# Decoder layer on one core: batch 1's v projection moved to steps 4 to 6, its q selections to steps 10 and 12

**Profiler page.** One profiled execution on the slowest core, in us unless ns is written; L12 is line 12 of the kernel. 1 busy time (PEld: TensorE's weight loads), 2 busy tenths in 40 slices (PEclk: granted clock), 3 DMA queues, 4 the chain that ended last, 5 costly groups with the idle time before them and its releaser, 6 DMA issues.

```text
span 120.0 us, 2670 instructions
## 1 busy us (share of the span) xinstructions
PE 111.8 (93%) x972; PEld 84.9 (71%) x972; DVE 91.9 (77%) x194; ACT 73.7 (61%) x161; POOL 51.2 (43%) x105
## 2 busy tenths in 40 slices
PE   5998899899999999999999999999999999999920
PEld 5965565576555545555555577999999999999920
DVE  6599969867778998988944357975996799965672
ACT  0967568587789998988787563445465524645200
POOL 7852260708988959568502000222433204422211
PEclk9999999999999999999999999999999999999997
DMA  1847698000000000000000000000000000100001
GB/s 38 251 149 280 172 425 347 12 0 0 0 5 5 0 0 5 0 0 0 5 0 0 0 5 0 0 0 5 0 0 0 3 0 8 44 0 0 5 0 44
DMA packets 2877, 5.43 MB, mean 45 GB/s; under 512 B 432, under 2 KB 2224, under 8 KB 2480
## 3 DMA queue, kind: packets, MB, share of 16 engines
q1 hardware_dynamic: 2000, 4.40, 10.3%
q10 hardware_dynamic: 864, 0.85, 2.2%
HBM read 4.99 MB, written 0.26 MB: 44 GB/s over the span
## 4 chain that ended last, share of the span: by engine, by line
PE 80%; issue 5%; DVE 5%; DMA 4%; ACT 2%; POOL 1%; POOLq 1%; SPq 0%; DVEq 0%
PE ring L1163 21%; PE o_bank L1087 15%; PE e_bank L1180 11%; PE ring L1029 9%; PE e_bank L1063 8%; DMA flip_sb<-x_flip_dram 4%; PE e_bank L946 2%; PE e_bank L1072 2%; PE e_bank L951 2%; DVE junk L680 1%; PE e_bank L947 1%; PE e_bank L1075 1%; PE e_bank L1124 1%; PE e_bank L929 1%; PE e_bank L1107 1%
## 5 line engine op out<-in xcount | busy, mean ns | idle before, releaser
L879 DVE TENSOR_REDUCE neg_max<-ring 128x2 f32<-128x1024 f32 x32 | 38.0, 1222 | 6.4 <-PE ring L1029 6.3
L516 ACT ACTIVATE probs<-e_bank 128x512 f32<-128x512 f32 x64 | 34.2, 596 | 8.1 <-PE e_bank L1063 7.5
L409 POOL TENSOR_TENSOR x<-x,scaled 128x256 f32<-128x256 f32 x14 | 10.4, 743 | 30.3 <-ACT scaled L560 17.9
L1087 PE MATMUL o_bank<-probs,v_aug 128*32 128x256 f32 x256 | 20.2, 391 | 0.0
L1063 PE MATMUL e_bank<-q_max,k_band 32*128 32x256 f32 x128 | 19.0, 326 | 0.3 <-ACT q_max L507 0.3
L1180 PE MATMUL e_bank<-wd_sb,ctx_sb 128*128 128x128 f32 x140 | 18.3, 274 | 0.0
L1180 PEld LDWEIGHTS e_bank<-wd_sb,ctx_sb 128*128 128x128 f32 x140 | 17.0, 191 | 0.0
L1029 PE MATMUL ring<-k_band,q_band 32*128 32x512 f32 x64 | 15.9, 493 | 0.3 <-ACT k_band L451 0.2
L821 DVE SCALAR_TENSOR_TENSOR silu<-tanh_sb,ring 128x512 f32<-128x512 f32 x18 | 12.3, 685 | 4.7 <-ACT tanh_sb L544 4.5
L829 DVE TENSOR_TENSOR ctx_sb<-ring,silu 128x512 f32<-128x512 f32 x18 | 12.5, 692 | 3.6 <-PE e_bank L1180 3.2
L560 ACT ACTIVATE scaled<-e_bank,weight 128x128 f32<-128x128 f32 x24 | 7.5, 365 | 11.8 <-PE e_bank L1180 11.8
(11 more groups left out here) (168 smaller groups left out, 200.7 us busy)
## 6 DMA issues: line engine op xcount, KB each, us to landing
wg_sb<-w_gate_dram SPq DMA_DIRECT2D x1, 1152.0 KB, 5.0
wu_sb<-w_up_dram SPq DMA_DIRECT2D x1, 1152.0 KB, 9.0
wd_sb<-w_down_dram SPq DMA_DIRECT2D x1, 1152.0 KB, 11.3
ctx_sb<-ctx_t_dram ACTq DMA_DIRECT2D x2, 256.0 KB, 5.4
flip_sb<-x_flip_dram SPq DMA_DIRECT2D x2, 128.0 KB, 5.2
x_sb<-x_rows_dram ACTq DMA_DIRECT2D x1, 128.0 KB, 4.2
x_sb<-x_rows_dram SPq DMA_DIRECT2D x1, 128.0 KB, 5.1
out_dram<-x SPq DMA_DIRECT2D x1, 128.0 KB, 1.8
```

What stands on the lines that cost most here:

```text
L409: nc.gpsimd.tensor_tensor(x2_b, x2_b, scaled[:, m % 2, :], ALU.add).then_inc(added, 1)
L516: nc.scalar.activation(probs[:, w % 3, 2 * jp + half, :, :], src[:, :].rearrange("p (c t) -> p c t", c=2), ACT.Exp, scale=SCALE).then_inc( ...
L879: nc.vector.tensor_reduce(neg_max[:, g, t, 2 * jp:2 * jp + 2], ring[n % 2][:, :, :], AX.X, ALU.max, negate=True).then_inc(maxima, 1)
L1087: last = nc.tensor.matmul(o_bank[32 * j:32 * j + 32, 0:T], v_aug[:, b, 2 * cp + cc, 4 * I_OF[s] + j, :], probs[:, w % 3, j, cc, :], start= ...
```

**Old kernel.**

| what | before |
|---|---|
| median of 3 runs (lowest to highest) | 121.56 us (121.53 to 121.62) |
| profiled execution, its own time | 121.71 us |
| span of the profiled execution | 120.0 us |
| TensorE matmuls, busy | 111.8 us (93%) |
| VectorE busy | 91.9 us (77%) |
| ScalarE busy | 73.7 us (61%) |
| GpSimd busy | 51.2 us (43%) |
| chain that ended last, share of TensorE | 80% |
| mean granted TensorE clock | 0.995 |

**Task.**

```python
x = layernorm(x + mixture_of_depths_rows(x))        # x1 in the kernel
q = einsum('btd,hdk->bhtk', x, Wq) + bq             # 16 heads of width 8
k = einsum('bsd,hdk->bhsk', ctx, Wk) + bk
v = einsum('bsd,hdk->bhsk', ctx, Wv) + bv
weights = softmax(einsum('bhtk,bhsk->bhts', q, k) / sqrt(8))
h = einsum('bhts,bhsk->bhtk', weights, v)
x = layernorm(x + (h @ Wo + bo))
x = layernorm(x + shared_expert(x) + sum_of_top_2_of_8_experts(x))
```

**Modification.** In step 0 the four products of batch 1 with wv go away, and so do the two copies of `v_of(1)` on ScalarE behind them. One product comes to step 4, one to step 5 and two to step 6; the two copies come to step 7. The constant products in front of the k selections of steps 4 and 5 (one each) and those into `o_bank` in steps 6 and 7 (two each) go, and one comes in front of the q projection of step 7. The wait for v moves from step 6 to the first `p_v`. The two q selections of batch 1 (four matmuls and one copy each) move from step 9 to 10 and from step 14 to 12.

```diff
 SIDE = {... 6: (("x1T", 1),), 7: (("q1", 0),), 8: (("q0", 3),),
-        9: (("q1s", 0),), 14: (("q1s", 1),)}
+        10: (("q1s", 0),), 12: (("q1s", 1),)}
-FILLED = (6, 7)
+V1_AT = {4: (0,), 5: (1,), 6: (2, 3)}
@@ scalar
-                if n == 0:
+                if n == max(V1_AT) + 1:
                     v_of(1)
@@ tensor, p_v
-                if w % 4 == 0 and w and cc == 0:
-                    pe.wait_ge(o_moved, w // 4)
+                if w % 4 == 0 and cc == 0:
+                    if w:
+                        pe.wait_ge(o_moved, w // 4)
+                    else:
+                        pe.wait_ge(v_ready, 2)
@@ tensor, side
                 if kind in ("k0", "k1"):
-                    if n > 3:
-                        keep_busy(dst, 1)
                     last = k_select_into(dst[:, :], int(kind == "k1"), i)
                 elif kind == "q1":
+                    keep_busy(dst, 1)
                     last = q_proj_into(dst, 1)
@@ tensor, steps
-                if n == 0:
-                    v_proj(1, range(SC))
+                if n in V1_AT:
+                    v_proj(1, V1_AT[n])
-                if n in FILLED:
-                    if n == FILLED[0]:
-                        pe.wait_ge(v_ready, 2)
-                    keep_busy(o_bank, 2)
```

More of the change, by code:

```diff
@@ L57 @@
 SIDE = {0: (("k0", 1),), 1: (("k0", 2),), 2: (("k0", 3), ("k1", 0)), 3: (("q0", 1), ("k1", 1)), 4: (("q0", 2), ("k1", 2)),
-        5: (("k1", 3),), 6: (("x1T", 1),), 7: (("q1", 0),), 8: (("q0", 3),), 9: (("q1s", 0),), 14: (("q1s", 1),)}
+        5: (("k1", 3),), 6: (("x1T", 1),), 7: (("q1", 0),), 8: (("q0", 3),), 10: (("q1s", 0),), 12: (("q1s", 1),)}
 STATS_1 = 2
-FILLED = (6, 7)
+V1_AT = {4: (0,), 5: (1,), 6: (2, 3)}
 CHAIN = ("oT", "hT", "attn", "x2T", "router")
```

**After the run.** Faster: a run takes 0.65% less time than it did.

The changed kernel takes 120.67 us (median of 5, 120.60 to 121.15) against 121.53 us of the kernel before beside it (121.48 to 121.62). The ratio is 0.9935, with a 95% interval of 0.9919 to 0.9952: 0.86 us less. The span of the profiled execution is 118.9 us, TensorE's matmuls are busy for 110.3 us. Times are of executions with a mean granted clock of 0.986 or more, unless a lower clock is given with them.

A forecast was written before the change was run, and what follows sets the result against it. The prediction took TensorE to bound the kernel almost throughout from step 0 to the end of attention. Savings of 0.89 + 0.22 = 1.11 us less 0.3 gave 0.8 us: 121.56 to 120.75 us, between 120.2 and 121.4.

The forecast's parts named there:

- The four v products of step 0 are 0.89 us of the chain: Step 0: batch 1's four v products lie on the chain of waits, so removing them saves 0.89 us on TensorE.
- In steps 4 to 6 they replace constant products one for one: no cost there: Steps 4 to 6: v products take the places of constant products, a pair costing 0.45 us, so nothing is added.
- Step 7 loses one constant product, 0.22 us less: Step 7: two constant products go and one comes, counted as 0.22 us saved on TensorE.
- almost throughout: Step 0 to the end of attention: TensorE is nearly always the chain, so matmul time removed should reach the end.
- About 0.3 us is given back, because the q selections filled a wait for GpSimd in step 9: Step 9: without the selections TensorE waits for GpSimd; roughly 0.3 us of hidden selections then cost time in step 10.
- The v copies on ScalarE count for nothing: Before step 8's exponentials: v copies, about 0.37 us each, counted as nothing because the q selection's copy leaves step 9.
- The strongest way to a slower kernel is the lost clock: Fewer constants and step 9's new wait cost TensorE its full clock of 1.00: 122.75 us; slower in any way, 0.11.
- The estimated price of 2 us: Cost of a lost clock: some 2 us of matmuls take twice as long, 120.75 + 2 = 122.75 us.
- the sum of 0.8 us: Whole kernel: 1.11 us saved on TensorE less 0.3 us given back around steps 9 and 10.

**Why the prediction was right, and where two of its terms were not.**

The main cause of the outcome is that batch 1's four v products left step 0. TensorE set the pace there, and they cost it 0.89 us on the chain of the kernel before. In steps 4 to 6 they took places where constant products had stood, so that nothing was added. With the v and constant products changed alone, and the q selections left in steps 9 and 14, the kernel took 120.58 us against 121.53, and its steps ran 1.04 us earlier from step 17 on: that is more than the whole change brought (0.86 us of the medians, 0.83 us at step 17).

Point by point:

- **The four v products of step 0 are 0.89 us of the chain.** Right. In the changed kernel the matmuls of step 0 follow each other without them. With the v products put back in step 0, and no constants in steps 4 to 6, the first transposed scores came 0.66 us later, which is 0.89 less the one v product of step 4 that lies on the chain before them (0.22 us). The Trainium skill, in "FP8 and Floating Point Precision", section TensorE Precision Notes, says that true float32 takes four passes through the array; an estimate from those four passes, if each takes one cycle a column at 2.4 GHz, is 4 x 128 / 2.4 = 213 ns or 0.21 us for one such product, and the trace's 0.45 us for two agrees.
- **In steps 4 to 6 they replace constant products one for one: no cost there.** Right that nothing was added. But 0.22 us was won, because the order in step 5 changed: the constant stood ahead of the last k selection, which ScalarE has to copy before it makes the first `q_max`; the v product stands behind it, while ScalarE copies. The k copy starts at 21.50 us in place of 22.78, 1.11 us sooner counted from step 0, where step 0 alone gives 0.89. With the v product put ahead of the selection instead, the transposed scores came 0.23 us later again.
- **Step 7 loses one constant product, 0.22 us less.** Wrong for the end. TensorE saved that time (from the first transposed scores to the scores of step 9 it took 4.05 us in place of 4.27) but was not what step 9 waited for. From the exponentials of step 7 on, the chain runs over ScalarE (exponentials, copy of q, 24.53 to 26.04 us) and GpSimd (split of q, then of the maxima, 26.10 to 27.76 us) to the product with the maxima at 27.81. With the v part alone, 1.14 us was won at step 6 and 1.36 at the scores of step 9, of which the wait for GpSimd took back 0.31: 1.05 us was left at the product with the maxima. The statement that TensorE is the chain "almost throughout" was read from a TensorE busy for all of a window from 24 to 27 us. It hid a second chain: in the kernel before, GpSimd had the second part of q ready at 28.53 us and the q selections that need it started at 28.67, the same 0.14 us later as with the v part alone, where TensorE did wait. So time that TensorE alone saved behind step 6 had hardly any way to reach the end.
- **About 0.3 us is given back, because the q selections filled a wait for GpSimd in step 9.** Right in kind, and close in size. Moving the q selections alone brought the product with the maxima 0.30 us forward, put the products with v of step 12 1.13 us back, and left 0.21 us of loss once step 14 had passed without them; that kernel took 121.79 us against 121.53.
- **The v copies on ScalarE count for nothing.** Right: they run from 25.93 to 26.57 us while GpSimd splits q, and the chain passes beside them.
- **The strongest way to a slower kernel is the lost clock.** It did not happen in the five runs of the changed kernel, but it is real: with no product in steps 4 to 6 beyond the kernel's other work, three of four executions took 126.12 to 127.34 us, at mean granted clocks of 0.924 to 0.934, and the one of them that was traced ran at half the clock from about 24.5 us to past 40 us. The estimated price of 2 us was too low; there it was 4.83 to 6.05 us more than the 121.29 us of the execution that kept its clock.

So the sum of 0.8 us met the measured 0.86 in part because two errors cancelled: 0.22 us counted in step 7 that did not arrive, and 0.22 us in step 5 that was not counted. By the terms, 0.89 + 0.22 + 0.22 = 1.33 us is saved on TensorE by the v part (1.36 in the rows); the wait in step 9 takes back some 0.3, which leaves the measured 1.04 us at step 17; less 0.21 us for the q part, that is 0.83 us.

**What to carry to other kernels.**

Work that is not needed yet is free where the engine waits for another one anyway, or where it takes the place of filler: move it out of the stretch that its own engine paces, and put it behind, not ahead of, the instruction that the next engine waits for. Before counting on time saved further along, look for the second chain: if one engine's busy share is full, find what its next wait would be and when that is ready. When a change has two parts, run each alone; here one part gained 1.04 us and the other lost 0.21.

**What the runs showed of the hardware that was not expected.**

The v and constant products of steps 4 to 6 bear on whether the clock holds. With the v products in step 0 and nothing in their place in steps 4 to 6, three of four executions lost clock. The kernel with the q selections moved alone differs from that one in the constant products, which it has, and beside them only in the place of the wait for v: all its ten executions kept a mean clock of 0.986 or more. In the one fall that was traced, the granted clock went from 1.00 to 0.50 at about 24.5 us and stayed there past 40 us, although TensorE was busy for 2.00 and 1.67 us of the 2 us windows from 20 to 24 us and for all of the half microsecond after them. The Trainium skill, in "TensorE: Matmul & The Clock Gate", section What's actually happening, gives the two levels, 1.2 and 2.4 GHz, and says that activity releases the throttle; the trace agrees on the levels, but here the clock fell with TensorE busy for most of the time, and then stayed low through windows that were fully busy (4.00 of 4.00 us from 36 to 40 us). The kernel before shows nearly the same busy time from 22 to 24 us, 1.68 of 2.00 us, and kept its clock, so these two busy times do not tell the two kernels apart:

```profile
22.00:24.00 2.00, 1.68 (x11) 1.20 (x12) 1.62 (x2) 1.10 (x3) 1.49 (x2) 1.00 0.00 0
```

One of six executions with the v product ahead of the k selection in step 5 also took 125.95 us, at a mean clock of 0.933, although that kernel has all the products of the changed one. What in those steps decides it stays open, and so does how near the changed kernel stands to that fall; none of its five runs shows it.
